# Seven half-size products for gate and up in three of four token blocks, with factors formed in the first

**Profile.** One profiled execution on the slowest core, in us unless ns is written; L12 is line 12 of the kernel. 1 busy time (PEld: TensorE's weight loads), 2 busy tenths in 40 slices (PEclk: granted clock), 3 DMA queues, 4 the chain that ended last, 5 costly groups with the idle time before them and its releaser, 6 DMA issues.

```text
span 689.8 us, 11103 instructions
## 1 busy us (share of the span) xinstructions
PE 672.2 (97%) x3363; PEld 560.3 (81%) x3363; DVE 313.8 (45%) x741; ACT 295.7 (43%) x636; POOL 352.9 (51%) x266
## 2 busy tenths in 40 slices
PE   4999999998999999999999999999999999999998
PEld 3877888887888888888888888888888888887776
DVE  5588777646322224622212742232472224234665
ACT  3586553236534425634322654333464333344210
POOL 2366300413886674687676388686548777400000
PEclk9999999999999999999999999999999999999999
DMA  8893551301553444344443244443434434200113
GB/s 295 321 412 128 204 215 61 88 28 51 170 154 110 141 165 153 119 146 144 144 144 124 84 146 145 145 129 96 153 103 156 149 105 119 81 1 1 62 61 123
DMA packets 32898, 92.74 MB, mean 134 GB/s; under 512 B 5552, under 2 KB 6128, under 8 KB 31312
## 3 DMA queue, kind: packets, MB, share of 16 engines
q1 hardware_dynamic: 22160, 60.92, 26.5%
q0 software_dynamic: 10320, 30.94, 13.5%
q10 hardware_dynamic: 368, 0.29, 0.2%
HBM read 82.17 MB, written 9.96 MB: 134 GB/s over the span
## 4 chain that ended last, share of the span: by engine, by line
PE 90%; ACT 4%; DVE 3%; issue 2%; ACTq 1%; DMA 0%; DVEq 0%
PE psD L1478 10%; PE psD L1479 10%; PE psD L1480 10%; PE psG L1478 6%; PE psG L1480 6%; PE psG L1479 6%; PE psU L1480 6%; PE psU L1478 6%; PE psU L1479 6%; PE psD L1561 2%; PE psD L1563 2%; PE psD L1562 2%; PE psG L1485 1%; PE psG L1484 1%; PE psT L1485 1%
## 5 line engine op out<-in xcount | busy, mean ns | idle before, releaser
L617 POOL TENSOR_TENSOR gu_lo<-gu_raw,gu_hi 128x1024 fp32r<-128x1024 f32 x44 | 113.1, 2571 | 101.1 <-ACT gu_hi L698 98.3
L1357 DVE TENSOR_TENSOR act_f<-psU,silu 128x512 f32<-128x512 f32 x44 | 30.4, 692 | 187.4 <-ACT silu L889 99.3
L653 POOL DMA_INDIRECT ab<-in_ab,idx_tab x88 | 86.4, 982 | 20.8 <-issue 17.7
L889 ACT ACTIVATE silu<-psG 128x512 f32<-128x512 f32 x44 | 26.2, 596 | 152.5 <-issue 86.7
L1478 PE MATMUL psD<-act_hi,dn_hi 128*128 128x512 f32 x176 | 69.0, 392 | 0.0
L1479 PE MATMUL psD<-act_lo,dn_hi 128*128 128x512 f32 x176 | 69.0, 392 | 0.0
L1480 PE MATMUL psD<-act_hi,dn_lo 128*128 128x512 f32 x176 | 68.6, 390 | 0.0
L617 POOL TENSOR_TENSOR dn_lo<-dn_raw,dn_hi 128x512 fp32r<-128x512 f32 x44 | 57.4, 1304 | 20.8 <-ACT dn_hi L698 20.8
L1478 PE MATMUL psG<-x_hi,gu_hi 128*128 128x512 f32 x132 | 54.2, 411 | 0.6 <-ACT silu L889 0.6
L656 POOL DMA_INDIRECT ad_raw<-in_ab,idx_down x44 | 45.1, 1024 | 13.4 <-issue 13.4
L1480 PE MATMUL psG<-x_hi,gu_lo 128*128 128x512 f32 x132 | 51.7, 392 | 0.0
(11 more groups left out here) (372 smaller groups left out, 1716.2 us busy)
## 6 DMA issues: line engine op xcount, KB each, us to landing
gu_raw<-in_gu SPq DMA_DIRECT2D x44, 512.0 KB
dn_raw<-in_dn SPq DMA_DIRECT2D x44, 256.0 KB
cond_w_raw<-in_cond_w SPq DMA_DIRECT2D x8, 1024.0 KB, 8.1
x_all<-in_x_t SPq DMA_DIRECT2D x4, 1024.0 KB, 6.7
out_t<-x_all SPq DMA_DIRECT2D x15, 256.0 KB, 2.1
tok<-h_scratch SPq DMA_DIRECT2D x3, 1024.0 KB, 5.5
ab<-in_ab,idx_tab POOLq DMA_INDIRECT x88
kraw<-in_kern SPq DMA_DIRECT2D x1, 1024.0 KB
```

The costliest lines, as they stand in the source:

```text
L617: pool.tensor_tensor(dst, x, hi, ALU.subtract).then_inc(s, 1)
L653: pool.indirect_dma_start(ab[:, par, g, :], None, a["ab"], bass.IndirectOffsetOnAxis(idx_tab[:, NGT * t + g, fc:fc + 1], 0)).then_inc(S[f" ...
L889: act.activation(silu[:], psG[:], ACT.Silu).then_inc(S["silu_s"], 1)
L1357: dve.tensor_tensor(act_f[:], psU[:], silu[:], ALU.mult).then_inc(S["act_f_s"], 1)
```

**Timings so far.**

| what | value |
|---|---|
| time, median of 3 runs | 693.28 us (692.95 to 696.05) |
| profiled execution: span | 689.8 us |
| TensorE busy | 672.2 us, 97% |
| GpSimd busy | 352.9 us, 51% |
| VectorE busy | 313.8 us, 45% |
| ScalarE busy | 295.7 us, 43% |
| moved by DMA | 92.74 MB, mean 134 GB/s |
| chain that ended last | TensorE 90%, ScalarE 4%, VectorE 3% |

**Task.**

```python
def _L1_cond_ref(x, W_gate, W_up, W_down, A_gate, B_gate, A_up, B_up, A_down, B_down, lora_indices, layer_idx):
    B, N, H, F = (4, 64, 512, 1376)
    SCALE = 0.5
    def lora_add(base, inp, A, B):
        Ab = A[layer_idx][lora_indices]
        Bb = B[layer_idx][lora_indices]
        t = jnp.einsum('bri,bni->bnr', Ab, inp)
        return base + jnp.einsum('bor,bnr->bno', Bb, t) * SCALE
    gate = lora_add(jnp.einsum('bnh,fh->bnf', x, W_gate), x, A_gate, B_gate)
    up = lora_add(jnp.einsum('bnh,fh->bnf', x, W_up), x, A_up, B_up)
    act = jax.nn.silu(gate) * up
    down = lora_add(jnp.einsum('bnf,hf->bnh', act, W_down), act, A_down, B_down)
    return down
```

**Modification.** With the features of the tokens and of the weights halved, and the gate and up weights taken as two rows of a 2 by 2 matrix, seven half-size products with sums of the factors give the four parts of gate and up. In the first block gate and up are still formed plainly; beside it VectorE forms four sums of weight parts (`add_weights`), these and the plain parts are split, and all seven factors, 1,792 KB a chunk, are stored to memory. The later blocks read the factors back, ready split, into two buffers. `unit` is one of the seven products, of 256 columns; ScalarE copies four partial results out (`keep`), VectorE adds them to the banks (`final`). The sums of the tokens (`sum_t`) and their low parts (`low_t`) are formed on VectorE at the end of a block. The low parts of gate, up and down move from GpSimd to VectorE; the rows of `ab` have one buffer instead of two.

```diff
+        factors = [sb(f"factors{k}", [P, 2, UNITS_W, 2 * P], F32R) for k in range(2)]
+        plain = [sb(f"gu_plain{k}", [P, 2, 2 * D], F32R, at=gu_at + k * half_gu) for k in range(2)]
+        sums_lo = sb("gu_sum_lo", [P, len(SUMS), 2 * P], F32R, at=gu_at + half_gu + 4 * 4 * D)
+        gu_sum = sb("gu_sum", [P, len(SUMS), 2 * P], F32, at=gu_at + half_gu + 4 * 4 * D)
...
+            def store_factors(fc, n, par):
+                sp.wait_ge(S["gu_lo_s"], 2 * (n + 1))
+                hi_lo = plain[par][:].bitcast(F32).rearrange("p k (u n) -> p k u n", n=2 * P)
+                sp.dma_start(place(fc)[:, :, 0:2], hi_lo[:, :, 0:2]).then_inc(S["factors_out"], 16)
+                sp.dma_start(place(fc)[:, :, 2:3], hi_lo[:, :, 3:4]).then_inc(S["factors_out"], 16)
+                sp.dma_start(place(fc)[:, 0, 3:], sums_hi[:].bitcast(F32)).then_inc(S["factors_out"], 16)
+                sp.dma_start(place(fc)[:, 1, 3:], sums_lo[:].bitcast(F32)).then_inc(S["factors_out"], 16)
...
+            def load_factors(fc, par):
+                alone(sp)
+                sp.dma_start(factors[par][:].bitcast(F32), place(fc)).then_inc(S[f"factors_in{par}"], 16)
...
+            def add_weights(n):
+                one = [gu_raw[:, q * 2 * P:(q + 1) * 2 * P] for q in range(4)]
+                s1, s2, s4, s3 = (gu_sum[:, k, :] for k in range(len(SUMS)))
+                dve.wait_ge(S["gu_in"], 16 * (n + 1))
+                dve.wait_ge(S["factors_out"], STORED * n)
+                dve.wait_ge(S["gu_lo_s"], 2 * n)
+                dve.tensor_tensor(s1, one[2], one[3], ALU.add).then_inc(S["gu_add"], 1)
+                dve.tensor_tensor(s3, one[0], one[2], ALU.subtract).then_inc(S["gu_add"], 1)
...
+            def sum_t(t, k, at):
...
+                for i in range(GI):
+                    own = slice(i * ITEM_T, (i + 1) * ITEM_T)
+                    one, other = ((x(0, 1, i), x(0, 0, i)), (x(1, 1, i), t_one[:, :, own]),
+                                  (x(1, 0, i), t_two[:, :, own]), (x(1, 1, i), x(0, 1, i)))[k]
+                    dve.tensor_tensor(T_SUM[k][:, :, own], one, other, ALU.subtract).then_inc(S["xt_sum"], 1)
...
+            def late(fc, t, taken):
+                if t < NTB - 1:
+                    if last(fc, 1):
+                        sum_t(t + 1, 0, taken)
+                    if last(fc):
+                        sum_t(t + 1, 1, taken)
+                        sum_t(t + 1, 2, taken)
...
+            def close(t, taken):
                 if t < NTB - 1:
                     low_x1(t + 1, taken)
+                    low_at(t + 1)
+                    low_t(t + 1, 0)
+                    low_t(t + 1, 1)
...
+                    open_tg(t + 1)
+                    low_t(t + 1, 2)
+                    sum_t(t + 1, 3, taken)
+                    low_t(t + 1, 3)
...
+            def plain_body(t):
...
+                    low_ad(n, par)
+                    if not last(fc):
+                        add_weights(n + 1)
+                        low_plain(n + 1, 1 - par)
+                    low_dn(n, par)
+                    if not last(fc):
+                        low_sums(n + 1)
+                    low_bu(1 - par, n + 1)
...
+                    dve.tensor_tensor(act_f[:], psU[:], silu[:], ALU.mult).then_inc(S["act_f_s"], 1)
+                    low_act(n, par)
+                    late(fc, t, taken)
...
+            def unit(u, par):
+                ps = (psG, psU, psX, psG, psU, psX, psG)[u][:, 0:GT]
+                for k in range(2):
+                    mm = product(ps, [factors[par][:, q, FACTOR_OF[u], k * P:k * P + P] for q in range(2)],
+                                 both(xt_hi, xt_lo, al, X_OF[u], k, al), k == 0 and u not in (U_S2, U_S4, U_S3), False)
+                mm.then_inc(S["u_ps"], 1)
```

More of the change, by code:

```diff
@@ L69 @@
 LINE = 128
+UNITS_W = 7
+UNITS_X = 4
+SNAPS = 4
+U_A11, U_S1, U_A12, U_S2, U_S4, U_A22, U_S3 = range(UNITS_W)
+B11, B21, B12, B22, T1, T2, T4, T3 = range(2 * UNITS_X)
+X_OF = (B11, T1, B21, T2, B22, T4, T3)
+SUMS = (U_S1, U_S2, U_S4, U_S3)
+FACTORS = (U_A11, U_A12, U_A22) + SUMS
+FACTOR_OF = tuple(FACTORS.index(u) for u in range(UNITS_W))
+STORED = 4 * 16
 CONST_W = {
@@ L566, in _, with plain_step @@
-            sp.wait_ge(S[f"h0_s{SUB - 1}"], 16)
+                sp.dma_start(tok0[:, s, :], h0_rows[0, :, s, :]).then_inc(S[f"load_in{s}"], 16)
+            sp.wait_ge(S[f"load_in{SUB - 1}"], 32)
             load_h0(1)
-            load_gu(0, 0)
+            load_gu(0)
             load_h0(2)
             load_h0(3)
+            raw_free(0)
+            load_gu(1)
+            store_factors(0, 0, 0)
+            def plain_step(fc, n, m, par):
+                load_dn(fc, n)
+                if not last(fc) and not last(fc, 1):
+                    raw_free(n + 1)
+                    load_gu(fc + 2)
+                if not last(fc):
+                    store_factors(fc + 1, n + 1, 1 - par)
+                else:
+                    sp.wait_ge(S["up_ps"], NF - 1)
+                    sp.wait_ge(S["factors_out"], STORED * NF)
+                    load_factors(0, 1 - par)
@@ L572, in load_second @@
+            for n in range(NF):
+                plain_step(n, n, n // 2, n % 2)
             def load_second():
@@ L582, in body, with load @@
             def body(t):
[L583 to L597, removed]
+                def load(fc, n, m, par):
+                    load_dn(fc, n)
+                    if t == 1 and isinstance(fc, int) and fc == 0:
+                        sp.wait_ge(S["up_ps"], NF)
+                    if not last(fc) or t < NTB - 1:
+                        sp.wait_ge(S["u_ps"], UNITS_W * (n - NF))
+                        load_factors(fc + 1 if not last(fc) else 0, 1 - par)
+                    if isinstance(fc, int) and fc == 0 and t == NTB - 1:
+                        sp.wait_ge(S["tg_ps"], NTB)
+                        sp.dma_start(wf_raw[:], a["wf"]).then_inc(S["late_in"], 16)
+                chunks(sp, t, load, 1, 2)
+            for t in range(1, NTB):
                 if t == 1:
@@ L658, in rows @@
                                         ).then_inc(S[f"ad_in{par}"], 16)
[L660 to L692, removed]
+            fixed_a(0)
+            rows(0)
+            rows(1)
+            for n in range(NF * NTB):
+                t, fc = divmod(n, NF)
+                if n + 2 < NF * NTB:
+                    rows(n + 2)
+                if fc == 1:
+                    fixed_b(t)
+                if last(fc, 1) and t < NTB - 1:
+                    fixed_a(t + 1)
         @block.scalar
@@ L844, in high_first, with high_t @@
                     high(first_hi[:, half, i:i + ITEM_T], x_all[:, half, bass.ds(col, ITEM_T)], S["x1_hi_s"])
+            def high_t(t, part):
+                for k in part:
+                    u = (T1, T2, T4, T3)[k]
+                    if t > 1 and k == 0:
+                        act.wait_ge(S["u_ps"], UNITS_W * NF * (t - 1))
+                    act.wait_ge(S["xt_sum"], GI * (4 * (t - 1) + k + 1))
+                    high(xt_hi[:, u], T_SUM[k][:], S["xt_hi_s"])
             def high_tg(t, k):
@@ L886, in step @@
+            def plain_body(t):
+                taken, placed = [], []
+                def step(fc, n, m, par):
+                    if not last(fc):
+                        high_plain(n + 1, 1 - par)
+                    high_bu(1 - par, m + par)
+                    high_ad(n, par)
+                    high_dn(n, par)
+                    if not last(fc):
+                        high_sums(n + 1)
                     columns(act, fc, t, taken, placed)
@@ L891, in step @@
                     high(act_hi[:, par, :], act_f[:], S["act_hi_s"])
-                    if first:
-                        act.wait_ge(S["fix_in"], 64 * (t + 1))
-                        act.wait_ge(S["h_ps"], C * t)
-                        high(bd_hi[:], fix_b[:], S["bd_hi_s"])
-                        high(bd_lo[HALF:P], fix_b[HALF:P], S["bd_hi_s"])
-                    if last(fc, 5) and t > 1:
+                    if last(fc, 3):
+                        high_bd(t)
+                chunks(act, t, step, 1, 3)
@@ new lines, in plain_body, with body, step @@
+                close(t, taken)
+                return placed
+            def body(t, put):
+                taken, placed = [], []
+                def step(fc, n, m, par):
+                    first = isinstance(fc, int) and fc == 0
+                    u = UNITS_W * (n - NF)
+                    if first:
+                        high_ad(n, par)
+                    keep(0, psG, u + U_A11 + 1)
+                    keep(1, psU, u + U_S1 + 1)
+                    high_dn(n, par)
+                    keep(2, psG, u + U_S2 + 1)
+                    if last(fc, 4) and t == 2:
+                        act.wait_ge(S["late_in"], 48)
+                        high(ra_hi[:], ra_raw[:], S["wf_hi_s"])
+                    if last(fc, 4) and t == 3:
+                        high(rb[:], rb_raw[:], S["wf_hi_s"])
```

(185 more changed lines are left out.)

438 lines of the change are left out of this document (215 added, 223 removed).

**Predicted.** The prediction took TensorE, busy 97% of the span, to bound the kernel: 693 - 16 (seven products) + 29 (first block) + 18 (block ends) = 724 us, range 704 to 748.

**After the run.** The kernel now needs 13.3% more time.

The changed kernel took 785.85 us (median of 4 runs, 783.36 to 789.54) against 693.5 us for the kernel before: ratio 1.133, 95% interval 1.129 to 1.137. It is slower, and by three times what was forecast.

A forecast was written before the change was run, and what follows sets the result against it.

The forecast's parts named there:

- TensorE bounds the kernel: Whole kernel: TensorE is busy 97% of the span, so every wait added to its chain counts.
- The first block, as a series of stores, four additions and three splits on VectorE: First block: stores 7 us, additions and splits 5 us in series; step about 12 us for 9.2, ten steps add 29 us.
- the forecast ring: First block, low_sums to next low_sums: stores, four additions, low_plain, low_dn, low_sums in series, about 12 us a step.
- The saving of the seven products: Later blocks: 42 matmuls of 256 columns take 5.0 us for 5.5, saving 0.5 us in 33 steps, 16 us.
- the copies of partial results (the snapshots) and the final sums fit beside TensorE: Later blocks: snapshots and final sums were claimed to fit beside TensorE; no time was added for them.
- The block ends, 6 us each: Three block ends: VectorE needs 9.5 us before ranks start, TensorE has about 4 us other work; 6 us each, 18 us.
- The later token sums: Block ends: the later token sums were claimed to delay the first step too; no separate size given.
- The rival way: Four stores overlap and land in 4 us, block ends stay hidden: then 677 us; chance of faster 0.07.

**Why the prediction was wrong.**

The direction was right, the size was not: 785.9 us measured where 724 was forecast, +92 us for +31. In the profiled runs the spans differ by 97.9 us, 67 more than forecast: about 16.5 of these lie in the first block, 21 in the ten steps of the three later blocks (14.5 us gained by the forecast, 6.5 lost), 19 at the block ends, and 10.6 ahead of the first block and behind the last. The main cause of the measured outcome is the first block, where the factors are formed and stored beside the plain products. Its step went from 9.5 to 14.0 us, +45.5 us in ten steps. The gather of the adapters' rows there has a single buffer and lands beside the 1,792 KB of stores. With a second buffer for these rows alone, and all stores as they were, the ten steps fell from 140.3 to 123.9 us and the kernel to 773.0 us. So 16.5 of the 45.5 us are shown to be the single buffer's; the other 29.0 are as many as were forecast for the stores and sums, and no run takes them away: with memory of their own for the sums as well, the ten steps fell by 3.8 us more.

Point by point:

- "TensorE bounds the kernel, so every wait added to its chain counts": held. It was busy 97% of the span before and 89% after.
- The first block, as a series of stores, four additions and three splits on VectorE, 12 us a step for 9.2 and +29 us: this step failed by what it left out (9.2 was low too: 9.5 on average before). The change also took one of the two buffers of the gathered rows away. The gather could then start only after the split of the rows before it, and ScalarE, in program order, held the split of `ad` (the turned rows of the adapters' down factors) behind it, which VectorE's additions follow. That closed a second, longer ring of waits, 14.0 us a step. With the second buffer given back 12.4 us a step remain, +29.0 us over the kernel before, and VectorE waits for the last store as forecast. That this meets the +29 us is in part luck: the step before and the step of the forecast were both too short by 0.3 to 0.4 us. With the sums given memory of their own instead, which shortens only the forecast ring, the kernel did not gain (791.0 us). With the stores cut to a sixteenth and the single buffer left, a step still took 11.8 us and ScalarE waited 3.0 us of it for the rows. With both the second buffer and the sums' own memory the ten steps took 120.1 us and the kernel 764.4; what holds the 25 us that are left over the kernel before is read from waits (the load of the down weights, behind the stores) and not shown by a run.
- The Trainium skill, page "DMA: Bandwidth & Descriptors", section "Issuing engines are not separate DMA queues", says that transfers started by ScalarE, SyncE and GpSimd share the same 16 DMA engines and interleave. The trace agrees: ScalarE stood 5.2 us a step for the gathered rows beside full stores (36.5 us in 7 waits) and 3.0 us beside small ones.
- The saving of the seven products, 0.5 us a step and 16 us in all: the price was nearly right, 0.4 us (9.76 to 9.36 us a step where nothing else waits), the sum was not. The step that failed is that the copies of partial results (the snapshots) and the final sums fit beside TensorE. They did so only in the middle steps of a block; in the later blocks TensorE waited 10.2 us for them. The first step of a block has no down product to fill that time: it took 9.1 to 9.6 us, where it had taken 7.0 to 7.4; this is read from the waits, and no run tried it. The last steps of the second and third block lost more. In one of them ScalarE had register loads (1.9 us in which the profile counts no work) and the two splits of the adapters' down factors ahead of the copies of the banks, TensorE waited 1.8 us and then ran at a granted clock of 0.59 for 4 us; the step took 12.4 us. Over ten steps the three later blocks took 3.4, 3.2 and 0.0 us more than before, where each was to gain 5.
- The block ends, 6 us each: the wait for the adapters' split factors came as forecast at two ends, 6.2 and 6.5 us, and was 2.3 us at the first. At the third end that was in part luck: VectorE needed 9.8 us for 9.5 forecast, but only 6.9 us of it were work, and 3.0 us it stood idle before and between the token sums. The later token sums were expected to delay the first step, but no time was entered for it: that wait was 4.2 to 4.4 us. Nor was the half clock after each wait, about 4.8 us at the third end. So the ends cost 35 us and not 18. With the second and third token sums formed after the splits, the first of these waits fell to 3.5 us at the last two ends. With the adapters' turned down rows (`ad`) split ahead of the last token sum the kernel took 776.6 us, 9 us less than the changed kernel.
- The granted clock as a cost was not in the sum at all. In the blocks of the kernel before it was 1.00 throughout, with TensorE idle for less than 1 us in any of their ten steps; after, with waits in every step, it was 0.87 in the first block, and 0.76 to 0.84 at the ends. How much of the first block's loss it makes up, no run separates. The Trainium skill, page "TensorE: Matmul & The Clock Gate", section "What's actually happening", gives two levels, 1.2 and 2.4 GHz. The trace agrees: matmuls of 256 columns start either 0.12 or 0.21 us apart.
- The rival way, stores in 4 us and hidden ends, did not come: from the first issue to the landing of the last store there were about 8 us (2.2 us until the last was issued, 5.7 us for it to land).

Open: the 7.6 us by which the stage ahead of the first block grew. TensorE waited 1.9 us for the low part of the adapters' first factors there and soon ran at the half clock (0.81 from 163.0 to 172.2 us); VectorE forms and splits the first chunk's sums in that stage, but it was not tried alone.

**What to carry to other kernels.**

When a change takes a second buffer away to make room, follow what refills that buffer round its whole ring, with every engine's program order in it: here ScalarE's waits for a gather grew from 6.2 to 53.2 us in the first block. A new stream of stores has to be priced by what it does to the transfers beside it, not only by its own landing. And a saving of 0.4 us a step on a TensorE that hardly idles was lost here to a few steps with waits, some of which cost their length and then some more at the half clock. It pays to ask which step of a block has the least other work to hide the new copies and sums behind.

**What the runs showed of the hardware.**

- After waits of 4.2 to 6.5 us at the block ends TensorE's matmuls of 256 columns ran at half the granted clock, 0.21 us apart for 0.12, for 2.7 to 6.1 us: each such wait cost some 1.2 to 2.6 us more than its length. The length of the wait alone did not decide it: two waits of 1.8 us in the later blocks were followed by 3.2 and 3.4 us at half the clock, one of 2.3 us at the first block end by none.
- A step that was freed from one ring met the next close behind: 14.0 us with the gather's ring, 12.4 with the stores' once the gather had its second buffer, 12.0 once the sums had memory of their own too, where ScalarE waited for the down weights, loaded behind the stores.
- Small VectorE instructions in a row started closer together than their durations say: the 16 splits of 128 columns took 3.3 us, 0.21 us each, where the duration of one was 0.29 us.
